# A windowed-attention kernel whose ScalarE, VectorE, GpSimd and DMA lists are reordered

### What is the reference?

```python
qkv = einsum('bhwc,oc->bhwo', group_norm(x), w_qkv)     # 32 groups of 2 channels
q, k, v = split(windows(qkv))                           # 16 windows of 9 pixels, 4 heads of 16
attn = softmax(einsum('bhwid,bhwjd->bhwij', q, k) * 16 ** -0.5 + bias)
canvas = zeros.at[windows].add(einsum('bhwij,bhwjd->bhwid', attn, v))
h1 = einsum('bhwc,oc->bhwo', canvas, w1) + b1
h1 = gelu(layer_norm(h1) * ln_g + ln_b)
out = x + einsum('bhwc,oc->bhwo', h1, w2) + b2
```

### Which lines change?

Four lists get a new order; no operation is added, removed or resized. ScalarE runs the first half's exponentials behind `copy_av(0)`, `copy_q(0)` and `copy_w(1)`. VectorE moves both halves' spreading of values, the group statistics' ends and `add_y`. GpSimd takes the layer norm's power ahead of the first half's weighing. SyncE reloads the residual x ahead of the next step's x.

```diff
--- before.py
+++ after.py
@@ -288,12 +288,12 @@
             def iteration(i, par):
                 if runs(i, par, LAG_SCORE):
                     get_v(i, par)
+                if runs(i, par, LAG_HID):
+                    load_res(i, par, LAG_HID)
+                if runs(i, par, LAG_PROJ):
+                    put_v(i, par, 0)
                 if runs(i, par, -1):
                     load_x(i, par, -1)
-                if runs(i, par, LAG_PROJ):
-                    put_v(i, par, 0)
-                if runs(i, par, LAG_HID):
-                    load_res(i, par, LAG_HID)
                 if runs(i, par, LAG_AV + 1):
                     get_o(i, par, LAG_AV + 1)
                 if runs(i, par, LAG_PROJ):
@@ -359,10 +359,10 @@
             def iteration(i, par):
                 if runs(i, par, 0):
                     group_rstd(i, par, 0)
-                if runs(i, par, LAG_SCORE):
-                    weigh(i, par, 0)
                 if runs(i, par, LAG_HID):
                     pixel_rstd(i, par)
+                if runs(i, par, LAG_SCORE):
+                    weigh(i, par, 0)
                 if runs(i, par, LAG_HID):
                     add_b2(i, par)
                 if runs(i, par, 0):
@@ -459,14 +459,14 @@
                     copy_v(i, par, 0)
                 if runs(i, par, LAG_HID):
                     copy_hid(i, par)
-                if runs(i, par, LAG_SCORE):
-                    exponential(i, par, 0)
                 if runs(i, par, LAG_AV):
                     copy_av(i, par, LAG_AV, 0)
                 if runs(i, par, LAG_PROJ):
                     copy_q(i, par, 0)
                 if runs(i, par, LAG_AV):
                     copy_w(i, par, 1)
+                if runs(i, par, LAG_SCORE):
+                    exponential(i, par, 0)
                 if runs(i, par, LAG_PROJ):
                     copy_k(i, par, 0)
                 if runs(i, par, LAG_AV):
@@ -609,37 +609,36 @@
                                         ALU.add).then_inc(y_added[u], 1)
 
             def iteration(i, par):
-                if runs(i, par, LAG_AV):
-                    widen_v(i, par, LAG_AV, 1)
                 if runs(i, par, LAG_SCORE):
                     shift(i, par, 0)
                 if runs(i, par, 0):
                     group_stats(i, par, 0)
                     group_var(i, par, 0)
-                if runs(i, par, LAG_SCORE):
-                    invert(i, par, 0)
-                if runs(i, par, 0):
-                    normalise(i, par, 0)
                 if runs(i, par, LAG_OUT):
                     add_y(i, par, 0)
                 if runs(i, par, LAG_HID):
                     pixel_var(i, par)
+                if runs(i, par, 0):
+                    normalise(i, par, 0)
+                if runs(i, par, LAG_SCORE):
+                    invert(i, par, 0)
+                if runs(i, par, LAG_AV):
+                    widen_v(i, par, LAG_AV, 1)
                 if runs(i, par, LAG_SCORE):
                     shift(i, par, 1)
                 if runs(i, par, 0):
                     group_stats(i, par, 1)
-                if runs(i, par, LAG_SCORE):
-                    widen_v(i, par, LAG_SCORE, 0)
-                if runs(i, par, 0):
                     group_var(i, par, 1)
                 if runs(i, par, LAG_SCORE):
                     invert(i, par, 1)
                 if runs(i, par, 0):
                     normalise(i, par, 1)
+                if runs(i, par, LAG_OUT):
+                    add_y(i, par, 1)
                 if runs(i, par, LAG_HID):
                     scale_hid(i, par)
-                if runs(i, par, LAG_OUT):
-                    add_y(i, par, 1)
+                if runs(i, par, LAG_SCORE):
+                    widen_v(i, par, LAG_SCORE, 0)
 
             whole(dve, iteration)
```

More of the change, by code:

```diff
@@ L361, in iteration @@
                     group_rstd(i, par, 0)
+                if runs(i, par, LAG_HID):
+                    pixel_rstd(i, par)
                 if runs(i, par, LAG_SCORE):
                     weigh(i, par, 0)
-                if runs(i, par, LAG_HID):
-                    pixel_rstd(i, par)
                 if runs(i, par, LAG_HID):
```

### What does the profiler show before the change?

How to read it: one execution, slowest core, us unless ns; L and a number is a source line. 1 busy time by engine, 2 the same in 40 slices (tenths; PEclk the granted TensorE clock), 3 DMA queues, 4 the chain that set the end, 5 groups by cost and what they waited for, 6 DMA issues and landing times.

```text
span 10395.9 us, 476982 instructions
## 1 busy us (share of the span) xinstructions
PE 9644.4 (93%) x186368; PEld 7742.2 (74%) x186368; DVE 8578.1 (83%) x28705; ACT 7590.2 (73%) x14330; POOL 4840.3 (47%) x4115
## 2 busy tenths in 40 slices
PE   8999999999999999999999999999999999999998
PEld 6777777777777777777777777777777777777776
DVE  7888888888888888888888888888888888888887
ACT  6777777777777777777777777777777777777776
POOL 4444444444444444444444444444444444444444
PEclk9999999999999999999999999999999999999999
DMA  5666666666666666666666666666666666666666
GB/s 143 169 169 169 169 169 170 168 166 169 169 169 168 170 169 168 168 169 170 170 170 169 169 170 168 168 169 167 169 169 169 170 168 168 168 169 168 169 168 157
DMA packets 4215498, 1744.98 MB, mean 168 GB/s; under 512 B 3403680, under 2 KB 4149792, under 8 KB 4215456
## 3 DMA queue, kind: packets, MB, share of 16 engines
q1 hardware_dynamic: 3003040, 1442.28, 55.1%
q10 hardware_dynamic: 1212416, 302.12, 13.4%
HBM read 894.12 MB, written 660.60 MB: 150 GB/s over the span
## 4 chain that ended last, share of the span: by engine, by line
DVE 41%; PE 34%; ACT 12%; issue 12%; DVEq 0%; ACTq 0%; DMA 0%; SPq 0%; POOL 0%; POOLq 0%
DVE vd L593 14%; PE ps L726 8%; PE ps L739 6%; ACT qbd L384 6%; PE ps L686 5%; PE ps L701 5%; PE ps L676 4%; DVE prob L569 4%; DVE xn L556 4%; DVE top L564 4%; ACT L404 3%; DVE total L576 3%; PE ps L714 3%; DVE xres L608 3%; DVE gn_st L529 3%
## 5 line engine op out<-in xcount | busy, mean ns | idle before, releaser
L331 POOL TENSOR_TENSOR gn_rstd<-gn_var,minus_half 128x4 f32<-128x4 f32 x1024 | 1034.3, 1010 | 4167.5 <-DVE gn_var L548 4167.5
L726 PEld LDWEIGHTS ps<-turned,vd 128*64 128x64 f32 x65536 | 2080.7, 138 | 596.6 <-ACT turned L410 519.3
L593 DVE TENSOR_SCALAR vd<-vc,cst 128x512 f32<-128x512 f32 x4096 | 2367.7, 638 | 0.1
L726 PE MATMUL ps<-turned,vd 128*64 128x36 f32 x65536 | 2287.9, 227 | 3.7 <-ACT turned L410 3.7
L410 ACT ACTIVATE turned<-ps 64x288 f32<-64x288 f32 x4096 | 1729.5, 422 | 181.8 <-PE ps L714 135.1
L564 DVE TENSOR_REDUCE top<-ps 128x64 f32<-128x576 f32 x1024 | 770.3, 752 | 1154.0 <-PE ps L701 1153.9
L339 POOL TENSOR_TENSOR wgt<-prob,total 128x288 f32<-128x288 f32 x2048 | 1427.6, 719 | 423.9 <-DVE total L579 423.9
L357 POOL TENSOR_TENSOR xres<-xres,b_row 81x1024 f32<-81x1024 f32 x512 | 1208.8, 2361 | 817.6 <-DMA xres<-in_x 817.6
L686 PE MATMUL ps<-wv_s,xn 128*90 128x128 f32 x8192 | 1097.5, 277 | 221.7 <-DVE xres L608 221.4
L714 PE MATMUL ps<-cst,wgt 128*128 128x128 f32 x8192 | 1299.2, 280 | 0.0
L393 ACT ACTIVATE vnat<-ps 90x512 f32<-90x512 f32 x1024 | 606.8, 593 | 930.6 <-PE ps L686 915.9
(11 more groups left out here) (68 smaller groups left out, 14211.5 us busy)
## 6 DMA issues: line engine op xcount, KB each, us to landing
o_scr<-att ACTq DMA_DIRECT2D x2048, 144.0 KB, 3.7
canvas<-o_scr SPq DMA_DIRECT2D x512, 576.0 KB, 5.7
vc<-v_scr SPq DMA_DIRECT2D x4096, 60.0 KB, 2.2
v_scr<-vnat SPq DMA_DIRECT2D x1024, 180.0 KB, 3.4
kmask<-knat SPq DMA_DIRECT2D x4096, 45.0 KB, 4.3
xin<-in_x SPq DMA_DIRECT2D x512, 320.0 KB, 3.3
xres<-in_x SPq DMA_DIRECT2D x512, 320.0 KB
out_y<-xres SPq DMA_DIRECT2D x512, 320.0 KB, 3.1
```

The source lines that it names most:

```text
L593: ins = nc.vector.tensor_scalar(view(vd[j], 0, P, h * HD, (8 * C, 4), (C, 8), (1, HD)), view(vc[q], 0, P, j * 8 * HD, (IMGS * HD, 4), (HD, ...
L726: ins = nc.tensor.matmul(ps[64 * e:64 * e + 64, to:to + 36], vd[r // 2][:, at:at + C], view(turned[r], 0, P, ((k * 4 + a) * 2 + e) * 18, ( ...
```

### How long did it take before?

| what | value |
|---|---|
| three executions, median (lowest to highest) | 10412.34 us (10390.59 to 10421.0) |
| the profiled execution, its span | 10397.7 us, 10395.9 us |
| granted TensorE clock | 0.997 |
| TensorE matmul busy | 9644.4 us (93%) |
| VectorE busy | 8578.1 us (83%) |
| ScalarE busy | 7590.2 us (73%) |
| GpSimd busy | 4840.3 us (47%) |
| DMA engines, mean of 16 | about 6 tenths in each slice |

### What happened to the run time?

Run time went up by 14.7%.

The changed kernel took 11942.78 us (median, 11938.07 to 11945.77); beside it the kernel before took 10410.31 us. The ratio is 1.1474, 95% interval 1.1454 to 1.1494: slower by 14.7%, or 1532 us, 3.0 us on each of the 512 steps. The forecast was 10020 us, faster, with a range up to 10500 us.

What follows compares the result with a forecast made beforehand. The prediction took a chain of waits across engines to bound the kernel at 20.3 us a step; a new chain of about 19.6 us would save 0.7 x 512 = 360 us, about 10040 us. It predicted 10020 us, range 9750 to 10500.

Steps and rivals of the forecast that it cites:

- The step that failed: VectorE's spreading of the second half's values: 1.66 us, with earlier residual loads keeping GpSimd's sum away from it.
- new loop: Later exponentials, first half's sum, second half's spreading, second scores' shift, its exponential, second q copy: about 19.6 us a step.
- the rival: Spreading starts with GpSimd's weighing (1.40 us), perhaps meets its 2.35 us residual sum: 21.0 us a step, 10750 us; slower 0.21.
- the old loop: Waits alternating between VectorE, TensorE and ScalarE, 20.3 us a step; moving first-half spreading and exponentials behind takes off about 5.2 us.
- the floor: TensorE's busy time, 18.8 us a step, the bound once the former chain shortens; not expected to be reached.

### Why was the prediction wrong?

**The main cause.** The spreading of the second half's values (four VectorE instructions that read and write SBUF) had been put where GpSimd's weighing and residual sum run back to back. Beside them it took 4.58 us and not 1.66, TensorE waited 3.1 us a step for the spread values, and behind most of these waits its clock was low. With the residual sum alone held back by one VectorE instruction, all else as changed, the kernel took 10365 us and not 11943: the sum's part of that collision accounts for 1578 us, against a loss of 1532.

**How that splits.** Between those two runs TensorE's wait fell from 1602 to 546 us in total, 2.1 us a step, which is what the spreading lost (4.58 to 2.50 us). Its busy time fell from 10275 to 9699 us, 1.1 us a step, for the same matmuls: that is the clock, nearly all of it. In one step of the changed kernel the granted clock was 0.62 in the 3.6 us behind the wait; with matmuls that nothing reads put into the wait it stayed 1.00 in the step shown. Over the changed kernel's whole span the clock was 0.926; with the sum held back TensorE still idled 1.0 us a step, and the clock was 0.999. In the changed kernel's own steps whose clock stayed full, TensorE's stretch from the wait to the second value projection took about 18.0 us, as with the sum held back, against 19.2 us in the mean where the clock fell.

**The step that failed.** The prediction put 1.66 us for the second half's spreading into its new loop, because the earlier load of the residual x would keep GpSimd's sum away from the spreading. The spreading took 4.58 us. The reason given is right for the old list: swapping the loads alone, with the old lists, took 9995 us, 4.1% less than before, because the sum ended just ahead of the first half's spreading. But the change had moved the other half's spreading to a new place, behind VectorE's reciprocal for the first half. That reciprocal releases GpSimd's weighing too, the sum follows the weighing in GpSimd's list, and the second scores, which the sum waits for as well, end at the same time (5019.71 us for the spreading's start, 5019.99 us for the scores' end). All became ready in the same microseconds. In the old order the sum would not have had its data by then: with the loads alone put back it waited 2.21 us for them, started after the spreading, and the kernel took 10371 us. The forecast placed the sum beside its old neighbour; the new one stood only in the rival.

**The rival was named and priced too low.** The prediction's strongest way to a slower kernel was that the spreading starts together with the weighing, takes turns with it, and so also meets the sum. This happened, turn by turn. Its price was set at the weighing's 1.4 us alone, 19.6 + 1.4 = 21.0 us a step. The prediction had read 2.35 us for the sum off the trace and did not add it; with it the rival would have said 23.35 us, against 23.3 measured, but that would have been partly luck. Measured, the step is made of 19.3 us without either collision, 0.84 us of the weighing, 2.08 us of the sum and about 1.1 us of the clock behind the longer wait, which stood in no term.

**What was right: the old loop.** The first half's spreading and the exponentials did leave the chain that set the time before. TensorE did become the floor once nothing held it up: with the second half's spreading moved into VectorE's wait for the group norm's pair sums, which TensorE computes, the kernel took 9585 us, 18.7 us a step with TensorE 99% busy; the floor forecast was 18.8 us.

**What was right in kind, wrong in size: the new loop.** The prediction put it at 19.6 us a step, without the collision. With the residual sum held back it was 20.2 us (10365 / 512); with the weighing held back too it was 19.3 us (9885 / 512). The 0.9 us between the two is the weighing beside the spreading, which the forecast had left out. With the sum held back, the chain does run as forecast through the exponentials, the first half's sum, the spreading and the second scores' shift. From there it goes on by the group statistics and TensorE to the next q copy, and not by the second exponential.

**How the trace compares with the Trainium skill.** The Trainium skill (SBUF — State Buffer, section "Who interferes with whom") says that VectorE and GpSimd share one pair of SBUF ports, that `tensor_scalar` can run in a mode that needs it, and that whoever issues first keeps it for its whole instruction while the other is blocked. The trace agrees: one spreading instruction took 2.56 us beside a 2.52 us sum, and about 0.48 us elsewhere. The same section says that `tensor_reduce` never contends on this chip. The runs fit that as far as they test it: with the loads swapped in the kernel before, VectorE's maximum of the scores started 0.13 us ahead of the sum and took 0.76 us beside it, as it did without it; it reads PSUM, so this is a weak test.

**What stays open.** Why the clock fell behind 406 of the 511 waits and not behind the other 105, which were about as long (3.1 us in the mean), no run shows. ScalarE's part of the change, the q copy ahead of the exponentials, was not run by itself.

### What carries over to other kernels?

When an operation moves to a new place in its engine's list, look up what the other engines do at that place after the change, not before it: a wait on data (here 1.93 us for a load) can be all that keeps two operations apart, and an earlier load takes it away. Here VectorE's SBUF-to-SBUF `tensor_scalar` lost 2.92 us (4.58 against 1.66) by sharing a stretch with GpSimd's elementwise work, and nothing in a place where VectorE waits for another engine and GpSimd is idle (1.64 us). An instruction that is late for TensorE can cost the clock behind the wait too: here 1.1 us a step behind waits of 3.1 us, and nothing behind waits of 1.0 us.

### What did the runs show that was not expected?

VectorE and GpSimd take turns instruction by instruction. A run of four short VectorE instructions beside a queue of GpSimd ones is not delayed once but again and again: 0.84 us by two weighings, then 2.08 us by the sum that came next in line. In the step shown the first spreading instruction took 0.39 us; each of the other three ended 0.28 to 0.29 us behind the end of a GpSimd instruction. GpSimd paid as well, if less: its weighing went from 719 to 772 ns and its sum from 2361 to 2513 ns.

The spreading is not the only work that the sum delays. With the loads alone put back the sum meets the group statistics, and there a VectorE product of two small SBUF operands (`gn_dev`, 128x4) took 435 ns in the mean, against 162 ns in the changed kernel.

Twenty matmuls more in TensorE's list brought a wait of 4.3 us in the mean that names no releaser, 251 times. It stands in front of `turn_w`, the first operation of a pass, and the loop, which holds two steps, is passed 252 times and so jumps back 251 times. Behind one such wait the granted clock was 0.50 over 5 us. The changed kernel has no such wait. No run isolates it. The Trainium skill (Runtime: NRT & Kernel Launch, section "Instruction fetch mechanics") says that a taken branch whose target is not in the loaded pages must wait for a fetch; that the longer loop crossed such a bound is a guess that fits the place and the count, and no run tried it.
